# Filter spectrum computed in the batch norm and expert stages, token stage as one sequence, expert loads written out

**Trace summary.** The page is one execution under the profiler, slowest core; times in us unless marked ns, Lnnn a source line. Parts: engine busy times, 40 slices in busy tenths (PEclk is TensorE's granted clock), DMA queues, the critical chain, the costliest instruction groups (busy, mean ns, idle before and its releaser), DMA issues. The chain is left out here.

```text
span 837.1 us, 12948 instructions
## 1 busy us (share of the span) xinstructions
PE 625.1 (75%) x4476; PEld 414.8 (50%) x4476; DVE 519.7 (62%) x1402; ACT 331.8 (40%) x635; POOL 273.4 (33%) x233
## 2 busy tenths in 40 slices
PE   1798465766886579999579999677878563998864
PEld 1676354555764332322357878662312122984753
DVE  0153978652745665676568873537466897833897
ACT  1242021443552225445235552112433973931552
POOL 6726502313300110010446773312010798500420
PEclk9997795797998559899669995566888875999987
DMA  8931221000000100000100000040001000000011
GB/s 285 313 126 52 76 77 51 16 3 0 1 2 1 67 0 1 1 1 1 35 11 7 13 13 6 1 179 0 1 0 36 0 0 1 1 4 1 0 26 26
DMA packets 18781, 30.02 MB, mean 36 GB/s; under 512 B 6434, under 2 KB 15650, under 8 KB 18082
## 3 DMA queue, kind: packets, MB, share of 16 engines
q1 hardware_dynamic: 16162, 19.80, 7.6%
q0 software_dynamic: 2560, 9.44, 3.3%
HBM read 27.25 MB, written 1.05 MB: 34 GB/s over the span
## 5 line engine op out<-in xcount | busy, mean ns | idle before, releaser
L156 POOL TENSOR_TENSOR norm_rstd<-norm_var,minus_half 128x16 f32<-128x16 f32 x16 | 47.4, 2965 | 311.1 <-DVE norm_var L150 311.1
L1247 ACT ACTIVATE m_g<-PS,w_slot 128x512 f32<-128x512 f32 x96 | 60.7, 684 | 71.9 <-PE PS L1301 64.5
L1200 DVE TENSOR_TENSOR m_gw<-m_g,PS 128x512 f32<-128x512 f32 x96 | 61.3, 683 | 41.1 <-PE PS L1309 27.4
L1301 PE MATMUL PS<-m_xT,w_slot 64*128 64x512 f32 x192 | 71.7, 700 | 6.9 <-ACT m_g L1247 6.8
L1325 PE MATMUL PS<-m_gw,w_slot 128*64 128x512 f32 x192 | 57.7, 672 | 0.0
L2047 ACT COPY rat_xf<-PS 64x512 f32<-64x512 f32 x32 | 33.1, 1033 | 10.2 <-PE PS L2103 9.9
L252 PE MATMUL PS<-w_base,tok_windows 128*128 128x128 f32 x128 | 20.0, 327 | 22.6 <-DMA tok_windows<-in_emb,tok_ids 21.9
L1309 PE MATMUL PS<-m_gT,m_sel 48*128 48x512 bf16 x96 | 24.3, 422 | 16.2 <-DVE m_gw L1200 10.5
L232 POOL DMA_INDIRECT tok_windows<-in_emb,tok_ids x32 | 30.5, 952 | 13.7 <-issue 9.1
L138 DVE BATCH_NORM_STATS2 norm_halves<-H 128x6 f32<-128x64 f32 x256 | 33.8, 209 | 1.3 <-PEq L2637 1.2
L2103 PE MATMUL PS<-w_slot,norm_xn 128*128 128x512 f32 x32 | 23.1, 863 | 14.0 <-DVE norm_xn L1984 14.0
(11 more groups left out here) (341 smaller groups left out, 1658.2 us busy)
## 6 DMA issues: line engine op xcount, KB each, us to landing
rff_routed<-in_routed SPq DMA_DIRECT2D x64, 129.0 KB, 2.2
rat_hf<-in_rat_taps SPq DMA_DIRECT2D x1, 2048.0 KB, 9.1
w_slot<-in_w_rat SPq DMA_DIRECT2D x1, 1589.0 KB, 12.5
w_slot<-in_w_win SPq DMA_DIRECT2D x1, 1378.5 KB, 5.8
w_slot<-in_w_m SPq DMA_DIRECT2D x1, 1329.0 KB, 6.0
w_slot<-in_w_early SPq DMA_DIRECT2D x1, 1092.0 KB, 6.4
out<-H SPq DMA_DIRECT2D x8, 128.0 KB, 2.2
win_v<-win_v SPq DMA_DIRECT2D x8, 97.5 KB, 2.1
```

The source lines that it names most:

```text
L156: nc.gpsimd.tensor_tensor(N.rstd[:], N.var[:], C.minus_half[:], ALU.pow).then_inc(S["norm_rstd"], 1)
L1200: nc.vector.tensor_tensor(gw[:, i % 2, half, :], g[:, i % 2, half, :], gate_bank[half], ALU.mult)\
L1247: nc.scalar.activation(g[:, i % 2, half, :], hid_bank[(n - 1) % 3], ACT.Gelu, bias=b1[:, s:s + 1])\
L1301: nc.tensor.matmul(hid_bank[n % 3], w1[lane(half), s, :], pair_of(xT, pair)[lane(half)], start=True, stop=True).then_inc(S["hid_ps"], 1)
```

**Starting point.**

| What | Value |
|---|---|
| Time, median of 3 runs | 836.45 us (833.51 to 837.74) |
| The profiled execution | 838.86 us, its span 837.1 us |
| TensorE busy | 625.1 us (75%) |
| VectorE busy | 519.7 us (62%) |
| ScalarE busy | 331.8 us (40%) |
| GpSimd busy | 273.4 us (33%) |
| Mean granted TensorE clock | 0.829 of full speed |
| ScalarE copies of `rat_xf`, 64 x 512, 32 in all | 1,033 ns each |

**Task.**

```python
# token embedding: a convolution of width 9 over token ids
idx = jnp.clip(x[..., None] + offsets, 0, INP_SIZE - 1)
h = jnp.einsum('btkh,ohk->bto', emb[idx], W) + b
...
# batch norm at the end of an attention layer
mean, var = jnp.mean(h, axis=(0, 1)), jnp.mean((h - mean) ** 2, axis=(0, 1))
y = jax.nn.relu((h - mean) * jax.lax.rsqrt(var + BN_EPS) * gamma + beta)
...
# gated experts (8 experts, top 2), twice
y_e = gelu(xn @ W1[e] + b1[e]) @ W2[e] + b2[e];  y = y + y_e * w_full[..., e, None]
...
# rational convolution: a filter for each of 64 x 64 channel pairs, from 8 taps above and below
a = concatenate([ones, denumerator]);  b = concatenate([zeros, numerators])
H_trunc = rfft(b, n=256) / rfft(a, n=256)
H = rfft(irfft(H_trunc), n=512)
Y = einsum('bli,ijl->blj', rfft(x, n=512), h0 + H)
y = irfft(Y)[..., :256, :]
```

**Change tried.** The filter's spectrum moves out of the rational convolution. The class `Coefficients` becomes `Filter`, and its steps are called in four stages: products with the taps (`transform`) and copies out of PSUM (`move`) in the batch norm's tail for steps 0 to 4 and at the head of the first expert stage for steps 5 to 7; `square` on ScalarE and `ratio` on GpSimd in the first expert stage; `invert` on VectorE, in 32 pieces of 128 x 128, in both expert stages and the window stage; `scale` on GpSimd in the second expert stage. The rational convolution starts with the forward transforms of the first four chunks and does the other four between its response groups, with their copies shared by ScalarE and VectorE.

The token stage becomes one sequence of eight chunks on a ladder with a spacing of 22. SyncE's loads of experts wait for the sixth chunk's gather and are written out without a loop. The window stage gets extra transposes on TensorE (`rouse`) at its start and end; the first expert stage loses its 24. Some normalisations use one fused `tensor_scalar` for each group in place of a subtraction and a product.

```diff
+def norm_apply_fused(nc, v, S, x_of, N, xn, it):
+    v.wait_ge(S["norm_rstd"], it + 1)
+    for w in range(W):
+        for g in range(G4):
+            at = slice(w * G4 + g, w * G4 + g + 1)
+            ins = nc.vector.tensor_scalar(xn[:, w, g], x_of(w)[:, g, :], N.mean[:, at], N.rstd[:, at],
+                                          ALU.subtract, ALU.mult)
...
 # token_convolution
             sp.dma_start(ids[:], dram["ids"]).then_inc(S["ids"], 16)
+            C.load(sp, "base")
             C.experts.load_route(sp)
+            sp.wait_ge(gathered[1], 16 * G4)
             C.load(sp, "early")
             C.load(sp, "gate")
-            C.experts.load(sp, range(CHUNKS // 2))
+            sp.wait_ge(gathered[5], 16 * G4)
+            C.experts.load(sp, (0, 1, 2, 3))
...
+            ladder([(34, lambda c: turn_windows(c, 0)), (52, lambda c: turn_windows(c, 1)), (71, turn_tails),
+                    (82, convolve), (117, turn_y)], 22)
...
 # Experts.load
-            with sp.Fori(0, SEGS) as j:
-                e = sp.value_load(self.route[0:1, bass.ds(c * SEGS + j, 1)], min_val=0, max_val=EXPERTS - 1)
-                sp.dma_start(self.routed[:, c, :, :].rearrange("p j n -> p (j n)")[:, bass.ds(j * RW, RW)],
-                             self.dram["routed"][bass.ds(e * P, P), :]).then_inc(self.loaded[c], 16)
+            for j in range(SEGS):
+                at = c * SEGS + j
+                e = sp.value_load(self.route[0:1, at:at + 1], min_val=0, max_val=EXPERTS - 1)
+                sp.dma_start(self.routed[:, c, j, :], self.dram["routed"][bass.ds(e * P, P), :]).then_inc(self.loaded[c], 16)
...
 # batchnorm_attention, TensorE and ScalarE
+            pe.wait_ge(S["FT"], CHUNKS)
+            spectra(0)
             pe.wait_ge(S["lower_sum"], CHUNKS + 1)
...
+            spectra(1)
             for c in range(CHUNKS):
                 pe.wait_ge(S["y"], c + 1)
...
+            for s in range(2, EARLY_STEPS):
+                spectra(s)
...
+            move_spectra(0)
+            move_spectra(1)
             for c in range(CHUNKS):
...
+            C.filter.square(act, 0)
+            move_spectra(2)
+            C.filter.square(act, 1)
+            move_spectra(3)
+            move_spectra(4)
...
 # gelu_moe, GpSimd: first expert stage (again), then second
+            if again:
+                pool.wait_ge(S["parts"], 5)
+                C.filter.ratio(pool, 0, scratch[:])
+                norm_rstd(nc, pool, S, C, N, 1)
+                C.filter.ratio(pool, 1, scratch[:])
+                C.filter.ratio(pool, 2, scratch[:])
+                pool.wait_ge(S["parts"], 10)
+                for s in range(3, 6):
+                    C.filter.ratio(pool, s, scratch[:])
+                prepare_next_rstd(nc, pool, C)
+                for s in range(6, STEPS):
+                    C.filter.ratio(pool, s, scratch[:])
+            else:
...
+                for s in range(4):
+                    C.filter.scale(pool, s)
+                prepare_next_rstd(nc, pool, C)
+                for s in range(4, STEPS):
+                    C.filter.scale(pool, s)
...
 # gelu_moe, VectorE and ScalarE, in step i
+                if again and i >= n_round:
+                    C.filter.invert(v, i - n_round)
+                elif not again and i in LATE_PIECES:
+                    C.filter.invert(v, 3 * STEPS + LATE_PIECES.index(i))
...
+                if again and 2 <= i < 8:
+                    C.filter.square(act, i)
...
 # window_attention, VectorE and TensorE
+                if 580 <= n < 644 and n % 8 == 4:
+                    C.filter.invert(vec, 2 * STEPS + (n - 580) // 8)
...
+                if n % 4 == 0:
+                    if 58 <= n < 228:
+                        rouse(nc, C, PS[3][:, 1, :], 5 if n < 115 else 3 if n < 172 else 1)
+                    if 560 <= n < 660:
+                        rouse(nc, C, PS[0][:, 1, :], 2 if n < 620 else 4)
...
+class Filter:
...
+    def ratio(self, pool, s, scratch):
+        pool.wait_ge(self.moved[0], s + 1)
+        pool.wait_ge(self.squared, s + 1)
+        of = self.of(s)
+        self.nc.gpsimd.tensor_tensor(self.inv[:, s], of[:, 0], of[:, 1], ALU.add).then_inc(self.power, 1)
+        num, den = self.raw[s][:, 0], self.raw[s][:, 1]
+        if s:
+            pool.wait_ge(self.sums, 2 * s)
+        self.nc.gpsimd.tensor_tensor(scratch, bcast(num[:, 1], 1, 2), den, ALU.mult).then_inc(self.terms, 1)
+        pool.wait_ge(self.terms, 2 * s + 1)
+        self.nc.gpsimd.tensor_tensor(den, bcast(num[:, 0], 1, 2), den, ALU.mult).then_inc(self.terms, 1)
+        pool.wait_ge(self.power, s + 1)
+        pool.wait_ge(self.terms, 2 * s + 2)
+        self.nc.gpsimd.tensor_tensor(of[:, 0], den[:, 0], scratch[:, 1], ALU.add).then_inc(self.sums, 1)
+        self.nc.gpsimd.tensor_tensor(of[:, 1], scratch[:, 0], den[:, 1], ALU.subtract).then_inc(self.sums, 1)
+
+    def invert(self, v, n):
+        s, k = n // 4, n % 4
+        at = self.inv[:, s, k * P:(k + 1) * P]
+        v.wait_ge(self.power, s + 1)
+        self.nc.vector.reciprocal(at, at).then_inc(self.inverted, 1)
+
+    def scale(self, pool, s):
+        pool.wait_ge(self.inverted, 4 * s + 4)
+        pool.wait_ge(self.sums, 2 * s + 2)
+        self.nc.gpsimd.tensor_tensor(self.of(s), self.of(s), bcast(self.inv[:, s], 1, 2), ALU.mult).then_inc(self.ready, 1)
...
 # rational_convolution, TensorE
-            for s in range(STEPS):
-                coefficients(s)
-                forward(s)
-            pe.wait_ge(S["ht"], STEPS)
-            pe.wait_ge(S["xf"], CHUNKS)
...
+            for c in range(W):
+                forward(c)
+            pe.wait_ge(C.filter.ready, STEPS)
+            for g in range(PAIRS // 2):
+                respond(g)
+                if g in (1, 3, 4, 5):
+                    forward({1: 4, 3: 5, 4: 6, 5: 7}[g])
...
 # rational_convolution, ScalarE
+            move_xf(0)
+            move_xf(2)
+            for g in range(PAIRS // 2):
+                if g in (2, 5, 6):
+                    move_xf({2: 4, 5: 6, 6: 7}[g])
+                real_parts(g)
```

More of the change, by code:

```diff
@@ L106, in rouse, with ladder @@
         nc.tensor.transpose(bank[:, 0:P], C["ident"], C["ident"])
+def ladder(stages, spacing, then=None):
+    for n in range(spacing * (CHUNKS - 1) + max(k for k, _ in stages) + 1):
+        for k, stage in stages:
+            if n >= k and (n - k) % spacing == 0 and (n - k) // spacing < CHUNKS:
+                stage((n - k) // spacing)
+        if then:
+            then(n)
 class NormBuffers:
@@ L183, in prepare_next @@
         norm_centre(nc, v, N.S, x_of, N, N.xc)
+    elif apply and fused:
+        norm_apply_fused(nc, v, N.S, x_of, N, N.xn, 0)
     elif apply:
@@ L240, in _ @@
             pe.wait_ge(C.sem("base"), C.count("base"))
[L241 to L282, removed]
@@ new lines, in turn_windows @@
+            def turn_windows(c, r):
+                w = c % W
+                if r == 0:
+                    pe.wait_ge(gathered[c], 16 * G4)
+                    if c >= W:
+                        pe.wait_ge(S["h_new"], c - W + 1)
+                else:
+                    pe.wait_ge(S["winT_low"], c + 1)
+                    pe.wait_ge(S["winT_high"], c + 1)
+                for k in range(2):
+                    for g in range(G4):
+                        at = (2 * r + k) * P
+                        ins = nc.tensor.transpose(PS[w][:, k, g * P:(g + 1) * P], win[:, c % slots, g, at:at + P], ident)
+                ins.then_inc(S["winT_ps0"] if r == 0 else S["winT_ps1"], 1)
@@ L285, in _, with copy_windows @@
         def _(act):
[L286 to L299, removed]
+            def copy_windows(c, r):
+                w = c % W
+                act.wait_ge(S["winT_ps1"] if r else S["winT_ps0"], c + 1)
+                nc.scalar.copy(winT[:, w, 2 * r + 1, :], PS[w][:, 1, :]).then_inc(S["winT2_high"] if r else S["winT_high"], 1)
@@ L303, in _, with copy_windows, add_bias, then @@
             v.wait_ge(C.sem("base"), C.count("base"))
[L305 to L322, removed]
+            def copy_windows(c, r):
+                w = c % W
+                v.wait_ge(S["winT_ps1"] if r else S["winT_ps0"], c + 1)
+                nc.vector.tensor_copy(winT[:, w, 2 * r, :], PS[w][:, 0, :]).then_inc(S["winT2_low"] if r else S["winT_low"], 1)
+            def add_bias(c):
+                v.wait_ge(S["y_ps"], c + 1)
+                nc.vector.tensor_tensor(groups(H[:, c * CW:(c + 1) * CW]), groups(PS[c % W][:, 0, 0:CW]),
+                                        bcast(C["tok_b"], 1, G4), ALU.add).then_inc(S["h_new"], 1)
+            def then(n):
+                if n == 215:
+                    v.wait_ge(S["h_new"], W)
+                    prepare_next(nc, v, H, C, True, False)
+                if n == 240:
+                    prepare_next(nc, v, H, C, False, True)
+            ladder([(39, lambda c: copy_windows(c, 0)), (57, lambda c: copy_windows(c, 1)), (119, add_bias)], 22, then)
```

(136 more changed lines are left out.)

254 lines of the change are left out of this document (111 added, 143 removed).

**After the run.** Change in run time: +3.9%.

The changed kernel took 869.09 us (median of nine runs, 865.99 to 872.84) against 837.04 us for the kernel before (ten runs, 832.49 to 839.19). The ratio is 1.0387, with a 95% interval of 1.0362 to 1.0411: slower by 32 us. The profiled execution took 868.6 us, its span is 866.8 us, and the mean granted TensorE clock rose from 0.829 to 0.847.

The account below looks back on a forecast made before the run. The prediction held that only the filter, mostly on VectorE, set the pace in the rational convolution's first 69 us. Its terms: 836 - 40 + 3 + 4 - 3 + 1 - 5 = 796 us, range 778 to 818, 0.94 for faster.

Parts of the forecast that it names:

- The first expert stage, forecast +4 us: First expert stage: 16 reciprocal pieces of 0.83 us and six squares fit mostly between VectorE's steps; plus 4 us.
- its slow case: Whole kernel: loads stay at 1.83 us and GpSimd's ratio steps stretch VectorE's gate products; about 849 us, slower given 0.03.
- The second expert stage, forecast +1 us: Second expert stage: it loses 1 us, entered as plus 1 us in the sum.
- The convolution, forecast -40 us: Rational convolution: filter work leaves, VectorE reaches the response loop some 17 us in instead of 68; stage loses 40 us.
- The token stage, forecast -5 us: Token stage: one sequence could end 10 us earlier, but 32 unrolled loads of 1.0 us end near 70 us; 5 us gain.
- The batch norm's tail: Batch norm's tail: five steps of products and ScalarE copies outlast it; plus 3 us.
- The window stage: Window stage: rousing TensorE there may give 3 us back.

**Why the prediction was wrong.**

The change made the kernel slower by 32 us because it put GpSimd's passes over the filter beside VectorE's normalisations, and each of VectorE's small fused scalings then waits for the GpSimd instruction that it meets. In the first expert stage sixteen scalings took 17.8 and 16.7 us; with GpSimd's steps held until they are done, and nothing else changed, they took 3.7 and 3.6 us, the stage 121.3 us instead of 154.3, and the kernel 838.8 us instead of 869.1. That is 30 of the 32 us. Held back in the second expert stage and in the convolution too, the kernel took 821.0 us, 16 us faster than before the change.

**The first expert stage, forecast +4 us, measured +37 us: the step that failed.** The forecast counted work: sixteen reciprocals and six squares, mostly between other steps. As work this came out right: the stage is 4.0 us longer than before when GpSimd is held apart, though at a granted clock of 0.92 instead of 0.87, so that the agreement is in part luck; and leaving out the sixteen reciprocals shortens it by only 0.9 us when GpSimd is not held. What the step put at nothing is the wait of VectorE for GpSimd, which was nearly idle in this stage before (6 us) and now runs for 74 us of it. The trace of before had an example: four subtractions took 4.22 us beside GpSimd's addition and 1.42 us without it. The prediction counted some 68 us of ratio steps and used that example, but only in its slow case, and there charged it to the gate products. Those did not suffer at all (median 680 ns). The new scalings did, and while they waited TensorE and ScalarE stood for up to 15.8 and 17.2 us at a time, because the gate products stand behind the normalisation in VectorE's order.

**The fused form.** The prediction gave the new form of the normalisation no term. It is sixteen instructions in place of eight, and each can meet a GpSimd pass. With the old two-step form, a subtraction and a product, put back in both expert stages, the normalisations of the first took 11.5 and 14.7 us, the stage 144.6 us and the kernel 848.8 us: better than fused, still far from the 2.8 us of before. Undisturbed, the fused form takes 3.6 us, so by these rows it was no saving either.

**The second expert stage, forecast +1 us, measured +12 us.** Its fused normalisation took 9.8 us beside GpSimd's scaling of the filter. Held apart it took 3.7 us and the stage still stood 9.7 us above before, with TensorE busy for 79.4 us in place of 74.75 at a lower mean clock (0.75 against 0.80). Eight more reciprocals of 0.95 us are on VectorE there, and the fused normalisation can't centre while it waits for the reciprocal root. With the two-step form put back and GpSimd's scalings left beside it, the stage took 101.3 us, 6.8 above before, at a mean clock of 0.78. That points to a cost of the new form itself here, but how the 9.7 us divide was not tried.

**The convolution, forecast -40 us, measured -25.6 us.** The mechanism was right, a size was off. VectorE was to reach the response loop 17 us into the stage; it took 29.2 us, because its scalings of two chunks (10.8 us instead of 1.9) waited for the rest of one 6.92 us clearing of the padding and the whole of the next. With the clearings held back, the loop was reached after 18.9 us and the stage lost 35.7 us; with subtraction and product in place of the scalings beside the unmoved clearings it lost 35.9 us.

**The token stage, forecast -5 us, measured +3.4 us.** The gain was to come from running the chunks as one sequence, 10 us earlier, less what the late expert loads took back. The guess of 1.0 us for a load written out was near (35.06 us for 32, 1.10 each), and so was the end of the loads near 70 us (72.3). The conclusion was a slip: loads that end near 70 us can't bring forward a stage that ended at 69.9. VectorE was done at 66.3 us and the stage waited for the loads. Moving sixteen of them on ended the stage at 66.2 us, 3.7 us before the old end and not 10, but made the next 5.6 us longer, and the kernel no faster (869.2 us).

**Smaller terms.** The batch norm's tail cost 4.7 us where 3 were forecast. The window stage gave 0.6 us where 3 were forecast; with GpSimd held apart in the stage before it, it gave 3.1 to 3.3, and in two other kernels in which its code is the same 7.4 and 8.8. So its size depends on more than this stage's code.

**The range.** 778 to 818 us with 0.94 for faster left no room for a contention of which the trace of before had shown a factor of three.

**What to carry to other kernels.**

An idle GpSimd beside a busy VectorE is not free room: before moving work there, list which VectorE instructions will run at the same time, by form, operand places and number, and charge those of the forms that waited here (the fused scalings of SBUF data, and beside passes that read SBUF also operations with two SBUF operands) with up to the length of the GpSimd instruction that each can meet. Reciprocals, and products with an operand in PSUM, needed no such charge here. If a normalisation sits in front of what TensorE waits for, hold the passes until it is done; here GpSimd's work stayed at 74 us in the first expert stage, and holding its passes in three stages turned +32 us into -16. When a wait is lifted, look where the same transfers fall next: of 7.1 us won at the end of one stage 5.6 were lost in the following one.

**What the runs showed of the hardware that was not expected.**

- A small instruction can cost as much as the other engine's large one: a scaling of 0.30 us took up to 7.00 us beside a clearing of 6.93 us. The two clearings kept their length (6.92 and 6.93 us beside the scalings, 6.92 us each when held behind them). Very small steps are hit as well: a 128x16 subtraction of the statistics took 1.39 us beside a ratio pass of 2.35 us, and 0.18 us without one.
- Which pairs wait depends on both sides. Beside the same clearing, subtractions with two SBUF operands took 0.43 us; beside ratio passes that read SBUF, four of them took 4.73 and 6.88 us instead of 1.42. Gate products with an operand in PSUM (0.68 us) and reciprocals (0.95 us) kept their time beside the ratio passes.
- A better granted clock that came with extra work did not shorten a stage. With the extra transposes the window stage's mean clock was 0.90 instead of 0.74, but TensorE was busy for 133.31 us instead of 120.55, and the stage went from 145.0 to 144.4 us. What the transposes cost and what the clock gave back was not tried apart. Among kernels with the transposes, all with the same code in this stage, a higher mean clock went with a shorter stage. The first two windows below are of the kernels before and after, the third of the one without the sixteen reciprocals of the first expert stage, the fourth of the one with the two-step normalisation in both expert stages (columns: the stretch in us, its length, busy us of TensorE's matmuls, its weight loads, VectorE, ScalarE and GpSimd, the granted clock, the DMA share, GB/s):

```profile
403.07:548.07 145.00, 120.55 (x1146) 100.60 (x1146) 92.14 (x205) 57.07 (x105) 80.19 (x104) 0.74 0.04 13
447.93:592.30 144.37, 133.31 (x1358) 115.46 (x1358) 99.20 (x213) 57.28 (x105) 80.05 (x103) 0.90 0.04 13
446.05:583.63 137.58, 125.85 (x1358) 108.33 (x1358) 98.69 (x213) 57.17 (x105) 79.98 (x103) 0.95 0.05 13
436.21:572.36 136.15, 123.29 (x1358) 106.15 (x1358) 98.54 (x213) 57.16 (x105) 80.68 (x103) 0.97 0.05 14
```

- The clock can fall late in a stage in which TensorE is busy. The first two windows below are of the kernel after, where it was at its upper level of 2.4 GHz (1.00) with TensorE busy for 19.13 of 20 us, and then at 0.55, mostly its lower level of 1.2 GHz. The last is of the kernel with the two-step normalisation in both expert stages, where it stayed at 1.00 in the 20 us as far from the stage's start. Why it stayed up there is open.

```profile
527.93:547.93 20.00, 19.13 (x232) 16.17 (x232) 15.55 (x31) 12.11 (x23) 14.19 (x16) 1.00 0.05 12
547.93:567.93 20.00, 18.65 (x134) 16.25 (x136) 7.88 (x15) 4.91 (x10) 5.74 (x15) 0.55 0.03 7
```

```profile
536.21:556.21 20.00, 17.19 (x210) 15.10 (x206) 12.94 (x38) 7.71 (x16) 8.15 (x20) 1.00 0.03 7
```
